# Joining the routing stage with the expert stage, and pacing the expert loop tile by tile

## The chip, the cores and the metric

The kernel runs on one core of one Trainium2 chip. The metric is device time in microseconds of the whole program. Three runs of the kernel before gave 1121.44, 1122.13 and 1122.66 us; the median, 1122.13 us, is the number to compare with. The profiled execution from which all durations here come took 1123.67 us by the same clock, and the span from its first to its last instruction is 1121.9 us.

## The reference, cut to what matters

There are 4096 tokens of 128 features (16 sequences of 256). The program is four blocks, each followed by a layer norm: a state-space block with a memory, a mixture of experts (layer 0), an attention block, and a second mixture of experts (layer 1). The change touches the two mixtures alone. What they compute, with tensors cut to the essentials:

```python
# layer 0: one expert a token, 8 experts, hidden width 256
logits = xf @ router_w                       # xf: layer-normed tokens, [4096, 128]
top_idx = argmax(logits); top_score = sigmoid(max(logits))
xe = xf * where(top_idx == e, top_score, 0)  # for each expert e
routed += (silu(xe @ gate_w[e]) * (xe @ up_w[e])) @ down_w[e]
shared = (silu(xf @ sh_gate) * (xf @ sh_up)) @ sh_down
out = hidden + routed + shared               # then x = layernorm(x + out)

# layer 1: the same with top_k = 2 experts a token, gates sigmoid(top scores)
out = shared(x) + sum over the two chosen experts of expert(x * gate)
```

## The kernel before, in words

For each layer the program runs `ffn_tokens` (tokens normed and turned, logits), then `route`, then `experts`. Each is a block: at its end all engines meet, so nothing of the next stage starts before the last engine is through.

`route` (from L970) is nearly all VectorE. For each choice `c` (one in layer 0, two in layer 1) it marks each token's best expert in `OH[c]`, TensorE counts the marks by two matmuls of 256 columns (L1053, L1054), and a chain of small VectorE operations (L1011 to L1032) turns counts into `POS`, the row of each token in a list sorted by expert, padded to tiles of 128 rows. Five more (L1034 to L1040) write into `TEX`, eight tiles to a number, the expert of each tile. Each operation waits for the one before it.

`experts` has three parts that overlap.

- The shared expert. Tokens go in 8 units of 512 over two halves of PSUM (`SLOTS = 2`): four gate and up matmuls (L1296), silu on ScalarE (L1257), the product on VectorE (L1192), down matmuls (L1304), the sum into `ACC` on VectorE (L1199). TensorE and ScalarE run this as a loop of 4 turns.
- The sorting out and back. VectorE scales rows by their gate (`scaled`, L1182), and GpSimd's queue scatters them, 32 indirect DMAs a choice (`send`, L1152), to the sorted list in DRAM. After the expert loop GpSimd scatters each finished tile back by token (`give`, L1158), 40 DMAs a choice. In layer 1 GpSimd issues all 64 sends, and then all 80 gives, in that order.
- The tile loop, over 40 tiles a choice in turns of 8 (`FLOW`), one of the 8 PSUM banks a tile. SyncE loads tiles (L1126) once all 32 sends of the choice have landed. A turn on TensorE is 8 transposes (L1320), then gate and up of 8 tiles (L1325), then down of 8 tiles (L1331). VectorE follows in the same three sweeps: copies of the turned rows (L1213), 8 products (L1216), 8 output copies (L1226) into `OG`, a ring of 32 tiles which is the memory of `ZS[0]`. ScalarE does silu (L1274) and copies the weights of a tile four ahead (L1264). A slot of `OG` is written again only when its give has landed. At the last turn of layer 1 VectorE also adds the rows of the first choice to `ACC` (L1228).

The tail takes 4 groups of 8 tiles: load by token (L1138), add, statistics (L1240, L1246), power on GpSimd (L1164), a product (L1168), 8 scalings on ScalarE (L1283), and in layer 1 the store (L1145). Two slots of the small arrays are shared by the groups in turn.

Of the kernel before, what the change touches and what calls it, by code (L numbers as in the profile page):

```python
# [969 lines left out]
def route(nc, sb, ps, sem, k, layer, choices):  # L970

    OH = [sb(f"OH{c}", [P, NE, NT]) for c in range(choices)]
    EQ = sb("EQ", [P, NE, NT])
    MX = [sb(f"MXR{c}", [P, NT]) for c in range(choices)]
    FI = sb("FI", [P, NT])
    CI = sb("CI", [P, NE, NT])
    ENDS, NTL, START, OFF, ZERO = (sb(n, [P, NE]) for n in ("ENDS", "NTL", "START", "OFF", "ZERO"))
    GT = sb("GT", [P, NE, NT])
    POSF = sb("POSF", [P, NE, NT])
    POS1 = sb("POS1", [P, NT])  # L980
    TE = sb("TE", [1, TILES, NE - 1])
    TEF = sb("TEF", [1, TILES])
    TED = sb("TED", [1, TILES // FLOW])
    s_link, s_mx, s_sig, s_oh, s_cnt, s_done = (sem(n) for n in (
        "route_links", "best_logit", "route_tanh", "experts_marked", "counted", "routed"))
    with nc.Block() as block:
        @block.vector
        def _(dve):
            link = Links(dve, s_link)
            link(nc.vector.memset(ZERO[:], 0.0))  # L990
            rev = k.c("eight").unsqueeze(2).broadcast_to((P, NE, NT))
            for c in range(choices):
                nc.vector.tensor_reduce(MX[c][:], k.LOG[:].rearrange("p e n -> p n e"), AX_X, ALU.max).then_inc(s_mx, 1)
                dve.wait_ge(s_mx, c + 1)
                best = MX[c][:].unsqueeze(1).broadcast_to((P, NE, NT))
                link(nc.vector.tensor_tensor(EQ[:], k.LOG[:], best, ALU.is_equal))

                link(nc.vector.tensor_tensor(EQ[:], EQ[:], rev, ALU.mult))
                link(nc.vector.tensor_reduce(FI[:], EQ[:].rearrange("p e n -> p n e"), AX_X, ALU.max))
                nc.vector.tensor_tensor(OH[c][:], rev, FI[:].unsqueeze(1).broadcast_to((P, NE, NT)),  # L1000
                                        ALU.is_equal).then_inc(s_oh, 1)
                if c + 1 < choices:
                    dve.wait_ge(s_oh, c + 1)
                    link(nc.vector.scalar_tensor_tensor(k.LOG[:], OH[c][:], -BIG, k.LOG[:], ALU.mult, ALU.add))
            for c in range(choices):
                dve.wait_ge(s_sig, c + 1)
                nc.vector.tensor_scalar(k.GATE[:, c], k.GATE[:, c], 0.5, 0.5, ALU.mult, ALU.add)
                dve.wait_ge(s_cnt, c + 1)
                within = ps[:, 1024 * c:1024 * c + 256].rearrange("p (e n) -> p e n", e=NE)
                total = ps[:, 1024 * c + 512:1024 * c + 768]  # L1010
                link(nc.vector.tensor_tensor_scan(CI[:].rearrange("p e n -> p (e n)"), k.c("ones2"), total, 0.0,  # L1011
                                                  ALU.mult, ALU.add))

                link(nc.vector.tensor_copy(ENDS[:], CI[:, :, NT - 1]))
                nc.vector.tensor_copy(OFF[:, 0:1], ZERO[:, 0:1])
                link(nc.vector.tensor_copy(OFF[:, 1:NE], ENDS[:, 0:NE - 1]))
                link(nc.vector.tensor_tensor(ENDS[:], ENDS[:], OFF[:], ALU.subtract))

# [45 lines left out]
def experts(nc, sb, ps, sem, dram, k, layer, choices):  # L1064
# [49 lines left out]
    with nc.Block(no_gpsimd_drain=True) as block:  # L1114
        @block.sync
        def _(sp):
            if layer == 0:
                load_projections(sp, dram, k)
            for c in range(choices):
                sp.wait_ge(s_in[c], 16 * NT)  # L1120
                for j in range(flow):
                    for p in range(FLOW):
                        if c or j:
                            sp.wait_ge(s_xc[p], c * flow + j)
# [1045 lines left out]
```

## Time and profile before

| what | us |
|---|---|
| median of three runs | 1122.13 |
| the profiled execution, by the same clock | 1123.67 |
| its span, first to last instruction | 1121.9 |
| layer 0: first routing operation to the last normed row | 384.6 to 542.9 |
| layer 1: first routing operation to the end | 883.1 to 1121.9 |
| TensorE matmuls busy, whole span | 878.9 |
| VectorE busy, whole span | 724.6 |
| GpSimd busy, whole span | 480.2 |

Times in the rows further down are microseconds from the start of the span. "PE" is TensorE's matmuls and "PEld" its weight loads, DVE is VectorE, ACT ScalarE, POOL GpSimd, SP SyncE. A q behind a name is the engine's sequencer. An indirect DMA of GpSimd shows as busy time of POOL, since it makes the descriptors. The granted clock of TensorE is given as a share of 2.4 GHz: 1.00 is 2.4 GHz, 0.50 is 1.2 GHz.

### The profile page before, as it was taken

What the parts mean: (1) busy time and instruction counts of PE and PEld (TensorE: products, weight loads), DVE (VectorE), ACT (ScalarE), POOL (GpSimd) and SP (SyncE); (2) the same over time, 40 slices, a digit from 0 to 9 for tenths busy, and PEclk for the clock granted to TensorE, in tenths of its full rate; (3) what the DMA queues carried; (4) which work ended last, traced back from release to release, by engine and by line L of the source; (5) the groups of instructions that cost most, each with busy time, mean ns of one, the idle gap of its engine ahead of it and who ended that gap; (6) DMA issues with size and microseconds to landing.
All of it is one profiled execution on the core that took longest, in us unless ns stands there. A gap on an engine that the chain in (4) does not pass through costs nothing. (4 is left out here: it accounts for less than half of the span.)

```text
span 1121.9 us, 25343 instructions
## 1 busy us (share of the span) xinstructions
PE 878.9 (78%) x8664; PEld 691.3 (62%) x8665; DVE 724.6 (65%) x1923; ACT 508.7 (45%) x1052; POOL 480.2 (43%) x665
## 2 busy tenths in 40 slices
PE   1679999999985778991557888888887678999930
PEld 0667888878864745991335555555555535999930
DVE  6358998889974544664476677777751455566635
ACT  0345544455431123561643566666664123466514
POOL 3102221122222065464434676667521057777763
PEclk9689999999985589996675999999997579999975
DMA  8060000000000011223344322323100012343515
GB/s 288 0 284 1 1 0 0 0 0 0 0 0 0 1 49 57 73 76 96 51 145 98 60 47 51 54 60 56 36 4 1 0 37 68 90 109 92 165 50 145
DMA packets 62379, 65.89 MB, mean 59 GB/s; under 512 B 12160, under 2 KB 54016, under 8 KB 61248
## 3 DMA queue, kind: packets, MB, share of 16 engines
q1 hardware_dynamic: 49504, 44.59, 14.9%
q0 software_dynamic: 12800, 20.31, 6.5%
q8 instruction: 46, 0.75, 0.3%
q14 instruction: 29, 0.24, 0.1%
HBM read 27.61 MB, written 24.23 MB: 46 GB/s over the span
## 5 line engine op out<-in xcount | busy, mean ns | idle before, releaser
L1687 DVE TENSOR_REDUCE attention_MXA<-ps 128x4 f32<-128x1024 f32 x128 | 154.9, 1222 | 58.0 <-PE ps L1841 57.6
L1754 ACT ACTIVATE XNT<-ps 128x512 f32<-128x512 f32 x256 | 140.9, 596 | 82.2 <-PE ps L1844 80.7
L1158 POOL DMA_INDIRECT by_token<-experts_ZS,experts_ID x120 | 115.9, 966 | 61.4 <-issue 34.5
L1152 POOL DMA_INDIRECT sorted<-experts_ZS,POS x96 | 95.0, 990 | 105.6 <-DVE experts_ZS L1182 79.1
L1518 POOL DMA_DIRECT2D ROWS<-QK x184 | 103.6, 566 | 45.7 <-POOLq L1380 18.6
L1832 PE MATMUL ps<-ROWS 50*128 50x256 bf16 x512 | 107.0, 289 | 17.0 <-PEq L1380 11.7
L1325 PE MATMUL ps<-experts_XGT,experts_WC 128*128 128x128 f32 x960 | 112.7, 279 | 0.0
L1325 PEld LDWEIGHTS ps<-experts_XGT,experts_WC 128*128 128x128 f32 x960 | 109.9, 194 | 1.0
L1836 PE MATMUL ps<-ROWS 53*128 53x256 bf16 x512 | 102.9, 279 | 0.8 <-ACT XNT L1754 0.5
L1841 PE MATMUL ps<-SI,DL 64*128 64x64 bf16 x1024 | 99.1, 196 | 0.0
L1844 PE MATMUL ps<-SI,DL 64*128 64x64 bf16 x1024 | 95.2, 192 | 0.0
L1841 PEld LDWEIGHTS ps<-SI,DL 64*128 64x128 bf16 x1024 | 87.4, 100 | 5.8
L1844 PEld LDWEIGHTS ps<-SI,DL 64*128 64x128 bf16 x1024 | 84.2, 97 | 3.3
L1216 DVE TENSOR_TENSOR experts_HG<-experts_SG,ps 128x256 f32<-128x256 f32 x120 | 50.6, 421 | 53.6 <-ACT experts_SG L1274 51.2
L1870 PE MATMUL ps<-XNT,attention_VSA 128*9 128x256 f32 x1024 | 69.9, 392 | 18.1 <-DVE attention_YAA L1695 16.9
L435 POOL TENSOR_TENSOR mamba_YSQ<-mamba_YSQ 128x256 f32<-128x256 f32 x16 | 11.8, 737 | 164.5 <-ACT mamba_YSQ L663 164.4
L1832 PEld LDWEIGHTS ps<-ROWS 50*128 50x128 bf16 x512 | 47.9, 96 | 54.2 <-issue 30.3
L1274 ACT ACTIVATE experts_SG<-ps 128x256 f32<-128x256 f32 x120 | 45.7, 381 | 74.6 <-PE ps L1325 74.6
L1296 PE MATMUL ps<-XNT,W 128*128 x128 | 61.1, 633 | 22.9 <-PEq L882 22.9
L1264 ACT ACTIVATE experts_WC<-W 128x512 f32 x120 | 74.1, 625 | 4.7 <-issue 4.3
L1296 PEld LDWEIGHTS ps<-XNT,W 128*128 128x128 f32 x128 | 25.5, 205 | 54.0 <-issue 54.0
L736 PE MATMUL ps<-XNT,W 128*128 (+4 forms) x256 | 58.0, 380 | 0.0
(297 smaller groups left out, 2138.5 us busy)
## 6 DMA issues: line engine op xcount, KB each, us to landing
sorted<-Z SPq DMA_DIRECT2D x3, 2580.0 KB, 15.2
experts_XG<-sorted SPq DMA_DIRECT2D x120, 64.5 KB
ROWS<-QK SPq DMA_DIRECT2D x200, 32.0 KB
ROWS<-QK POOLq DMA_DIRECT2D x184, 32.0 KB, 3.4
W<-w SPq DMA_DIRECT2D x2, 2304.0 KB, 9.6
experts_ZS<-by_token SPq DMA_DIRECT2D x8, 512.0 KB, 6.7
WD<-wd SPq DMA_DIRECT2D x2, 1152.0 KB, 13.2
out<-X SPq DMA_DIRECT2D x4, 512.0 KB, 3.2
```

The source lines that it names most:

```text
L1152: nc.gpsimd.indirect_dma_start(out=xs[c], out_offset=bass.IndirectOffsetOnAxis(ap=k.POS[:, c, n:n + 1], axis=0), in_=ZS[c][:, n], in_offse ...
L1158: nc.gpsimd.indirect_dma_start(out=ys[c], out_offset=bass.IndirectOffsetOnAxis(ap=ID[:, g:g + 1], axis=0), in_=OG[:, g % RING, 0:D], in_of ...
L1264: nc.scalar.activation(WC[:, p % KEPT_W], W1[:, bass.ds(which[p], 1), :].rearrange("p a f -> p (a f)"), ACT.Copy).then_inc(s_wc, 1)
L1296: last = nc.tensor.matmul(ps[:, 2048 * p + 512 * i:2048 * p + 512 * i + 512], W1[:, NE, i * P:i * P + P], k.XNT[:, bass.ds((turns * p + j) ...
L1325: last = nc.tensor.matmul(bank(p, i * P, i * P + P), WC[:, p % KEPT_W, i * P:i * P + P], XGT[:, p], start=True, stop=True)
L1518: engine.dma_start(k.RW[r:r + AD, i, p, :, at], k.QK[64 * hh:64 * hh + 64, i, PAIRS[c][i], cols]).then_inc(s, 16)
L1687: nc.vector.tensor_reduce(MX[:, p].rearrange("p t (b a) -> p b t a", b=2)[:, :, :, m], ps[:, 1024 * (m % 2):1024 * (m % 2) + 1024].rearran ...
L1754: nc.scalar.activation(PR[:, h // 4 % 2, other % 4], bank(1, h), ACT.Exp, scale=BASE[other % 2]).then_inc(s_ex, 1)
L1832: nc.tensor.matmul(o1, k.RW[r1, 0, p1, i1 // 2, x1 * T + t * P:x1 * T + t * P + P], k.RW[r1, 1, p1, i1 // 2, x1 * T:x1 * T + T], start=Tru ...
L1836: nc.tensor.matmul(o2, k.RW[r2, 1, p2, h2 // 2, x2 * T + t * P:x2 * T + t * P + P], k.RW[r2, 0, p2, h2 // 2, x2 * T:x2 * T + T], start=Tru ...
L1841: last1 = nc.tensor.matmul(o1[:, at:at + HROWS], k.DL[d1, 0, m], k.SI[d1, i1 // 2], start=False, stop=(m == 1))
L1844: last2 = nc.tensor.matmul(o2[:, at:at + HROWS], k.DL[d2, 1, m], k.SI[d2, h2 // 2], start=False, stop=(m == 1))
```

## The change

1. `route` is gone as a stage. Its operations stand in `experts`: those of the first choice ahead of the shared expert's second part; in layer 1 those of the second choice between parts 6 and 9 of it. GpSimd waits for `s_pos` before the sends of a choice, and TensorE and ScalarE for `s_tex` before they read `TEX`.
2. The shared expert goes in 16 parts of 256 tokens over three stages of PSUM of two banks each, and the counts have the two banks left. TensorE issues the next part's gate and up ahead of this one's down. All its loops are written out.
3. The tile loop has 39 tiles a choice (the most that can hold rows). It is written out, and paced: in step `i` TensorE turns tile `i+2`, does gate and up of tile `i`, and down of tile `i-2`. VectorE copies out tile `i-3`, multiplies tile `i-1`, keeps the turned rows of tile `i+2`. One semaphore serves a whole kind of step.
4. In layer 1 the adds of the first choice lie one to a step in the last 8 steps.
5. The tail has groups of 8, 8, 8, 4 and 4 tiles. Of the last, ScalarE scales two tiles and VectorE two.

The diff, cut to its core:

```diff
+AHEAD, BEHIND = 2, 2
+USED = (B * T - P) // P + NE
+TAIL = [(0, 8), (8, 8), (16, 8), (24, 4), (28, 4)]
+PARTS = 2 * UNITS
+STAGES = 3
+SECOND_BEST, SECOND_COUNT, SECOND_PLACE = 6, 6, 8
...
     def give(c, i):
-                g = c * TILES + i
-                pool.wait_ge(s_og[i % FLOW], c * flow + i // FLOW + 2)
+                g = c * USED + i
+                pool.wait_ge(s_og, g + 1)
...
             for c in range(choices):
+                pool.wait_ge(s_pos, c + 1)
                 for n in range(NT):
                     send(c, n)
...
+            best(0)
+            gate(0)
+            scaled(0, 0)
+            hidden(0)
+            place(0)
+            tile_experts(0)
+            for u in range(1, PARTS):
+                accumulated(u - 1)
+                hidden(u)
+                if u < chunks:
+                    scaled(0, u)
+                if choices > 1 and u == SECOND_BEST:
+                    best(1)
+                if choices > 1 and u == SECOND_PLACE:
+                    gate(1)
+                    place(1)
+                    tile_experts(1)
+                if choices > 1 and u >= SECOND_PLACE:
+                    scaled(1, u - SECOND_PLACE)
+            accumulated(PARTS - 1)
...
+            for g in range(AHEAD):
+                rows_kept(g)
+            for i in range(tiles + BEHIND + 1):
+                if i > BEHIND:
+                    out_rows(i - BEHIND - 1)
+                if 0 < i <= tiles:
+                    products(i - 1)
+                if i + AHEAD < tiles:
+                    rows_kept(i + AHEAD)
+                if choices > 1 and tiles - chunks <= i < tiles:
+                    first_choice(i - tiles + chunks)
...
+            dve.wait_ge(s_plink, len(TAIL))
+            for t in range(n // 2, n):
+                last = nc.vector.tensor_scalar(X[:, a + t, :], ACC[:, a + t, :], MV[:, p, t, 0:1], MV[:, p, t, 1:2],
+                                               ALU.subtract, ALU.mult)
...
+            for g in range(-KEPT_W, tiles):
+                if g >= 0:
+                    act.wait_ge(e_gu, g + 1)
+                    nc.scalar.activation(SG[:, g % FLOW], bank(g % FLOW, 0, FF), ACT.Silu).then_inc(e_si, 1)
+                ahead = g + KEPT_W
...
+                if ahead < tiles:
+                    weights(ahead, which)
...
+            for u in range(PARTS):
+                gate_up(u)
+                if u == 0:
+                    count(0)
+                if u >= 1:
+                    down(u - 1)
+                if choices > 1 and u == SECOND_COUNT + 1:
+                    count(1)
+            down(PARTS - 1)
...
+            def turned(g):
+                p = g % FLOW
+                pe.wait_ge(s_ld[p], 16 * (g // FLOW + 1))
+                if g >= FLOW:
+                    pe.wait_ge(s_og, g - FLOW + 1)
+                nc.tensor.transpose(bank(p, 0, P), XG[:, p, 0:D], k.c("ident")).then_inc(s_xt, 1)
...
+            for g in range(AHEAD):
+                turned(g)
+            for i in range(tiles + BEHIND):
+                if i + AHEAD < tiles:
+                    turned(i + AHEAD)
+                if i < tiles:
+                    expert_gate_up(i)
+                if i % USED == 0 and i < tiles:
+                    pe.wait_ge(s_tex, i // USED + 1)
+                if i >= BEHIND:
+                    g = i - BEHIND
...
+                    expert_down(g, which)
```

How it moves instructions. First VectorE at the start of the expert work in layer 0. Before, these rows stand from the end of the route stage (`POS`, `TEX`) to the first products of the shared expert (`HS`), with two branches where a stage ends and the next begins:

```order
L1032 CAST POS<-route_POS 128x32
L1034 TENSOR_TENSOR route_TE<-route_START,C 1x280
L1036 TENSOR_REDUCE route_TEF<-route_TE 1x40
L1038 TENSOR_TENSOR route_TEF<-route_TEF,C 1x40
L1039 TENSOR_REDUCE route_TED<-route_TEF 1x5
L1040 CAST TEX<-route_TED 1x5
L986 UNCONDITIONAL_BRANCH
L1179 UNCONDITIONAL_BRANCH
L1186 COPY experts_ZS<-TID 128x32
L1182 TENSOR_TENSOR experts_ZS<-XF,GATE 128x4x128 x2
L1192 TENSOR_TENSOR experts_HS<-experts_SS,ps 128x1024
```

Now the marks (`OH`), the token column, the first scaling and the first product stand ahead of the chain that ends in `POS`:

```order
L1132 TENSOR_TENSOR experts_OH<-C,experts_FI 128x256
L1136 COPY experts_ZS<-TID 128x32
L1138 TENSOR_SCALAR GATE<-GATE 128x32
L1118 TENSOR_TENSOR experts_ZS<-XF,GATE 128x4x128
L1180 TENSOR_TENSOR experts_HS<-experts_SS,ps 128x512
L1146 SCALAR_TENSOR_TENSOR experts_CI<-C,ps 128x256
```

The first rows are scaled and the first part of the shared expert is multiplied before `POS` is made; GpSimd's first send follows `POS` at once, without an end of stage between.

Second, TensorE in the tile loop. Before, one turn of eight tiles begins like this (`TEX` read, eight transposes, then gate and up of one tile after the other, later the downs):

```order
L1314 TENSOR_LOAD TEX
L1314 ISA x2
L1318 ISA
L1320 MATMUL ps<-C,experts_XG 128x128 x8
L1323 ISA
L1325 MATMUL ps<-experts_XGT,experts_WC 128x128 x4
L1323 REGISTER_ALU
L1325 MATMUL ps<-experts_XGT,experts_WC 128x128 x4
```

Now one step of the loop, with the read of `TEX` that comes in one step of eight:

```order
L1358 MATMUL ps<-C,experts_XG 128x128
L1365 MATMUL ps<-experts_XGT,experts_WC 128x128 x4
L1391 TENSOR_LOAD TEX
L1391 ISA x2
L1373 REGISTER_ALU
L1373 ISA
L1373 MATMUL ps<-WD,experts_HG 128x128
L1373 ISA
L1373 MATMUL ps<-WD,experts_HG 128x128
```

One transpose, four gate and up matmuls and two down matmuls alternate, each kind for another tile. The number of matmuls a tile is the same.

Third, VectorE in the tile loop. Before, of one turn the last kept rows, the eight products and the eight output copies:

```order
L1212 COPY experts_ID<-experts_XG 128x1
L1213 COPY experts_XGT<-ps 128x128
L1216 TENSOR_TENSOR experts_HG<-experts_SG,ps 128x256 x8
L1226 COPY experts_ZS<-ps 128x128 x8
L1212 COPY experts_ID<-experts_XG 128x1
```

Now one step and the start of the next:

```order
L1227 COPY experts_ZS<-ps 128x128
L1219 TENSOR_TENSOR experts_HG<-experts_SG,ps 128x256
L1213 COPY experts_ID<-experts_XG 128x1
L1214 COPY experts_XGT<-ps 128x128
L1227 COPY experts_ZS<-ps 128x128
```

An output tile for GpSimd comes out once a step instead of eight in a burst.

## Rows read from the trace of the kernel before

**Rows 1.** Windows: window, length, PE, PEld, DVE, ACT, POOL busy (instructions), clock, DMA.

```profile
968.00:1071.00 103.00, 103.00 (x916) 102.23 (x915) 65.96 (x282) 60.83 (x140) 78.23 (x82) 1.00 0.40 114
```

**Rows 2.** Timeline, layer 1, GpSimd and VectorE: start, us, engine, line, operation [idle before].

```profile
883.13 0.07 DVE L990 MEMSET route_ZERO<- 128x8 f32 x1 [0.34 <-PEq L908]
905.14 1.31 POOL L1152 DMA_INDIRECT sorted<-experts_ZS,POS  x1 [43.75 <-DVE experts_ZS L1182]
1088.61 0.96 POOL L1158 DMA_INDIRECT by_token<-experts_ZS,experts_ID  x1 [0.30 <-issue]
```

**Rows 3.** Timeline, layer 0, the routing and the first shared unit.

```profile
384.58 0.07 DVE L990 MEMSET route_ZERO<- 128x8 f32 x1 [0.34 <-PEq L908]
389.42 0.69 DVE L1011 TENSOR_TENSOR_SCAN route_CI<-C,ps 128x256 f32<-128x256 f32 x1 [2.07 <-PE ps L1054]
394.78 0.18 DVE L1032 CAST POS<-route_POS 128x32 uint32<-128x32 f32 x1
396.25 0.16 DVE L1040 CAST TEX<-route_TED 1x5 int32<-1x5 f32 x1
398.37 9.79 PE L1296 MATMUL ps<-XNT,W 128*128 x16 [8.98 <-PEq L882]
412.41 7.03 PE L1296 MATMUL ps<-XNT,W 128*128 x16
```

**Rows 4.** Timeline, layer 0: sends, first transposes, last give.

```profile
398.51 1.36 POOL L1152 DMA_INDIRECT sorted<-experts_ZS,POS  x1 [32.21 <-DVE experts_ZS L1182]
421.68 0.68 DVE L1182 TENSOR_TENSOR experts_ZS<-XF,GATE 128x512 f32<-128x512 f32 x1
421.73 1.46 POOL L1152 DMA_INDIRECT sorted<-experts_ZS,POS  x1 [0.30 <-issue]
...
439.84 0.96 POOL L1152 DMA_INDIRECT sorted<-experts_ZS,POS  x1 [0.30 <-issue]
449.65 1.25 PE L1320 MATMUL ps<-C,experts_XG 128*128 128x128 f32 x8 [3.21 <-issue]
515.14 0.96 POOL L1158 DMA_INDIRECT by_token<-experts_ZS,experts_ID  x1 [0.30 <-issue]
```

**Rows 5.** DMA issues: tensor, queue, count, KB, median us to landing.

```profile
out<-X SPq DMA_DIRECT2D x4, 512.0 KB, 3.2
sorted<-experts_ZS,POS POOLq DMA_INDIRECT x96, 2.3
C<-qscale SPq DMA_DIRECT2D x1, 64.0 KB, 2.2
```

**Rows 6.** Chain that ended last, layer 1: start, us, what.

```profile
953.09 2.24 issue
955.33 1.16 PE ps L1320 x8
956.49 8.85 PE ps L1325 x64
...
1051.95 7.26 PE ps L1325 x64
1059.20 3.57 PE ps L1331 x32
1062.78 0.87 PE ps L1320 x8
```

**Rows 7.** Timeline, the tail of layer 1.

```profile
1111.81 1.64 POOL L1164 TENSOR_TENSOR experts_MV<-experts_MV,POWER 128x8 f32<-128x8 f32 x1 [1.65 <-DVE experts_MV L1249]
1113.76 3.18 ACT L1283 ACTIVATE X<-ACC,experts_NB,experts_MV 128x128 f32<-128x128 f32 x8 [0.38 <-POOL experts_NB L1168]
```

**Rows 8.** Groups of instructions by line: busy us, mean ns | idle before.

```profile
L1216 DVE TENSOR_TENSOR experts_HG<-experts_SG,ps 128x256 f32<-128x256 f32 x120 | 50.6, 421 | 53.6 <-ACT experts_SG L1274 51.2
L1274 ACT ACTIVATE experts_SG<-ps 128x256 f32<-128x256 f32 x120 | 45.7, 381 | 74.6 <-PE ps L1325 74.6
```

**Rows 9.** The power on two columns: ns min, median, max.

```profile
L456 POOL TENSOR_TENSOR RSTD<-mamba_MV,POWER x16: 698/704/722, 121.8 to 356.1; 128x2 f32 x14, 128x2 f32<-128x2 f32 x2
```

More of the change, by code:

```diff
@@ L1279, in _ @@
-            for g in range(GROUPS):
+            for g in range(-KEPT_W, tiles):
[3 more added lines that the diff above has]
+                ahead = g + KEPT_W
+                if ahead % USED == 0 and ahead < tiles:
+                    act.wait_ge(s_tex, ahead // USED + 1)
+                if ahead % USED % FLOW == 0 and ahead < tiles:
+                    which = experts_of(ahead // USED, ahead % USED // FLOW)
+                if ahead < tiles:
+                    weights(ahead, which)
@@ new lines, in gate_up, with down @@
+            def gate_up(u):
+                if u >= STAGES:
+                    pe.wait_ge(s_acc, u - STAGES + 1)
+                for i in range(4):
+                    last = nc.tensor.matmul(stage(u, T * i, T * i + T), W1[:, NE, i * P:i * P + P],
+                                            k.XNT[:, T * u:T * u + T], start=True, stop=True)
+                last.then_inc(s_gu, 1)
+            def down(u):
+                pe.wait_ge(s_h, u + 1)
+                for t in range(2):
+                    for f in range(2):
+                        last = nc.tensor.matmul(stage(u, P * t, P * t + P), HS[:, u % STAGES, f, P * t:P * t + P],
+                                                WD[:, NE, f], start=(f == 0), stop=(f == 1))
+                last.then_inc(s_dn, 1)
@@ new lines, in count @@
+            def count(c):
+                pe.wait_ge(s_oh, c + 1)
+                oh = OH[c][:].rearrange("p e n -> p (e n)")
+                nc.tensor.matmul(counts(c, 0, 256), k.c("ahead"), oh, start=True, stop=True)
+                nc.tensor.matmul(counts(c, 256, 512), k.c("ones"), oh, start=True, stop=True).then_inc(s_cnt, 1)
+            for u in range(PARTS):
+                gate_up(u)
[5 more added lines that the diff above has]
+                    count(1)
@@ new lines, in expert_down @@
+            def expert_down(g, which):
+                p, one = g % FLOW, which[g % USED % FLOW]
+                pe.wait_ge(e_h, g + 1)
+                for f in range(2):
+                    last = nc.tensor.matmul(bank(p, 2 * P, 3 * P), HG[:, p, f * P:f * P + P],
+                                            WD[:, bass.ds(one, 1), f].rearrange("p a f -> p (a f)"),
+                                            start=(f == 0), stop=(f == 1))
+                last.then_inc(e_dn, 1)
+            for g in range(AHEAD):
+                turned(g)
```

395 lines of the change are left out of this document (166 added, 229 removed).

## The prediction

> **What bounds the kernel now.** I first split the span by stage, then asked of each stage which engine never rests there. In the window over layer 1's tile loop TensorE is busy 103.00 of 103.00 us at clock 1.00 [rows 1]. That looks like the bound, and in layer 0 it is. In layer 1 it is not. GpSimd's timeline runs from its first send at 905.14 to its last give at 1088.61, and it holds 64 sends and 80 gives: 183.5 us, or 1.283 us each [rows 2]. A give is 0.96 us and the idle ahead of it 0.30, so 1.26 us each is simply what it costs. GpSimd has no real gap in layer 1: its first send and its count of DMAs set the end. The chain of waits names TensorE, because it enters GpSimd's queue only where a wait was last satisfied; a reader must lay the two beside each other.
>
> In layer 0 there are 32 sends, at 398.51 to 439.84, and TensorE starts its tiles only at 449.65 [rows 4]. A tile costs a turn over eight: 7.26 + 3.57 + 0.87 = 11.70 us, 1.4625 a tile [rows 6]. GpSimd at 1.26 is quicker than that, but output tiles come in bursts of eight, so its last give starts at 515.14 [rows 4].
>
> **The start of each layer.** Before, sends wait for all of the routing and for the end of the stage. The change sets the first send behind `POS` of the first choice alone. Routing starts at 384.58, VectorE begins to wait for the counts at 389.42 - 2.07 = 387.35, and the chain from the scan to `POS` takes 394.96 - 389.42 = 5.54 us. The new counts stand behind TensorE's first part of the shared expert, which is a quarter of the sixteen instructions of a turn: 7.03 / 4 = 1.76 us at the high clock. The first turn took 9.79 instead of 7.03, so a start after little work runs at the low level [rows 3]; I take 3.5 us. So: TensorE begins at about 384.9, is through at 388.4, counts until 390.5 (2.07, the wait in [rows 3]), and `POS` is there at 396.05. VectorE's token column, first scaling (0.68 [rows 4]) and half product fit under the counting. First send 396.1 instead of 398.51 in layer 0. In layer 1 the same 11.6 us after 883.13 gives 894.7 instead of 905.14, since there it no longer waits for the second choice's chain: 10.4 us earlier. If the counts run at the high clock it is 1 us better in each layer; a late start of a written-out program, 1 us worse.
>
> **Layer 0.** Sends keep their 41.3 us from first to last (439.84 - 398.51), so the last starts at 437.4. It lands 2.3 us later, and a 64 KB load takes 2.2 [rows 5]: first transpose at 441.9, where it was 449.65. Can the shared expert be done by then? Before, TensorE's work ended at 449.65 - 3.21 = 446.4. It now starts 13.5 us earlier (384.9 against 398.37), pays 2.1 for the counts and stalls while VectorE is in the chain: VectorE is away from 390.5 to 398.7 (5.54, then 1.6 for the tile experts [rows 3], then about 1.0 for a sum and a product), and TensorE has two parts up and one down, 4.5 us, to do. That is 3.7 us idle, and up to 2.8 us of low clock behind it (9.79 - 7.03). In all 438.7 to 441.5: just hidden behind the sends.
>
> The loop then costs 39 x 1.4625 = 57.0 us. Filling and draining it I put at 2.5 us: a copy ahead, and silu 0.38, product 0.42 [rows 8], half a microsecond of down, a copy and the handoffs behind. The last give starts at 441.9 + 59.5 = 501.4, not 515.14: 13.7 us earlier. Of this 7.7 is the start, 1.5 the fortieth tile, 4.5 the end of the bursts.
>
> Is 1.4625 kept when the steps alternate? Per tile VectorE is busy 65.96 / 70.4 = 0.94 us, ScalarE 0.86, GpSimd 1.26, all under 1.46 (70.4 tiles in 103 us [rows 1]). A product needs silu 0.38 and 0.42 after gate and up; its down comes a step and more later, about 2.4 us, so 0.5 us of queueing on ScalarE or VectorE stays hidden. I take no loss. Below nothing is excluded: TensorE had no gap. Above, the reads of `TEX` are the risk (first rival).
>
> **Layer 1.** GpSimd: first send 894.7, then the old 183.5, less two gives (2.5), plus 1.5 because the second routing now runs on VectorE beside the sends. Last give at 1077.2, not 1088.61: 11.4 us earlier. The 1.5 comes from one row: a send took 1.46 instead of 0.96 beside a two-input operation of VectorE [rows 4]. With some ten such wide operations in the second routing, a third of them striking, it is 1.5; none 0, all about 5. Here the Trainium skill ("SBUF — State Buffer", Practical consequences) would say otherwise: `tensor_tensor` does not lock GpSimd out of writing descriptors, copies and `tensor_scalar` in two-port modes do. By that rule the term is about 0 and the sum 1.5 less; this row speaks against it.
>
> TensorE must stay ahead. It begins at about 883.5 instead of 905.1, that is 21.6 earlier, and pays about 19.5: counts 3.1, the stall of layer 0 3.7, the second marking 2.5, the second chain 4.6, low clock twice 5.6. So the tiles begin near 951 (the old work ended at 953.09 [rows 6]), and the last is out at 951 + 78 x 1.4625 + 2.5 = 1067.6. It has 9.6 us to spare, 0.12 a tile. The adds of the first choice in the last eight steps make VectorE late there by 3 us at most, within this cover; without it they would cost that.
>
> **The tail.** The last power starts at 1111.81 and takes 1.64 on eight columns; on two it took 0.70 [rows 7, 9]; on four I put 1.0. But there are still two slots: VectorE may not write the last group's averages before ScalarE is through with the third group, at 1113.76 - 0.38 = 1113.38. From there 0.7 for averages, 1.0 power, 0.3 product, and two scalings of 0.4 each: 1116.3, where the kernel before ends at 1116.94 [rows 7]. So only 0.6 us a layer (0 if the power costs as on eight columns, 1 if as on two). In layer 1 the last store is half as large: between 3.2 and 2.2 us [rows 5], I take 0.5.
>
> **Sum.** 13.7 + 0.6 + 11.4 + 0.6 + 0.5 = 26.8 us. The profiled execution took 1123.67 for a span of 1121.9, so it becomes 1096.9; the median lies 1.5 lower: **1095.3 us**. Its own range, from the bounds above, is 1091 to 1100.
>
> **Rivals.**
> A. The loop does not hold 1.46. A read of `TEX` stood between the old shared part and the first transpose, where TensorE idled 2.24 us for nothing visible [rows 6]. Before, later reads hid behind 32 queued down instructions. Now each comes between a tile's gate and up and another's down, which waits for VectorE, so less may be queued. If half of it shows, 1.1 us, layer 0 loses 5.5 and layer 1 11 less its 9.6: 1102. In full: 1119. For it: the gap; against it: downs are ready half a microsecond early.
> B. GpSimd is held more in both layers: all wide operations strike, and scalings too. Some 16 more strikes of 0.5 us: 1103. Against it: GpSimd averages only 0.02 us over a plain give [rows 2].
> C. The other side. The handoffs leave TensorE short rests in each step, and the granted clock falls. At the low level a tile costs 2.93 us, as the first turn in layer 1 shows in part: 8.85 against 7.26 [rows 6]. Break-even: 117x - 9.6 = 26.8, x = 0.31 us a tile, so from a fifth of the tiles at low clock the change is slower. With half of them it is 0.73 x 117 - 9.6 = 76 us more: 1171. Against it: the window holds clock 1.00 [rows 1], and no engine but TensorE is full. The Trainium skill has this as a case of its own ("TensorE: Matmul & The Clock Gate", A second HAM failure mode): short idles between groups as PSUM banks are cycled made the clock swing. That is the rule against this change.
>
> **Numbers.** Forecast 0.62, A 0.20, B 0.12, C 0.06. Up to A's half and B in full the range reaches 1108, and 1090 below. This kernel's runs tell 0.2%, 2.2 us, from nothing. All of the forecast and B lie below that, A nearly; C above: faster 0.92, within 0.2% 0.02, slower 0.06.
>
> **What would show it.** First send about 11.6 us after the first routing operation in both layers; 0.96 and 0.30 in nearly all GpSimd rows, none waiting for VectorE in layer 1; first transpose of layer 0 at 441 to 443 with SyncE's load as its releaser; 57 us from there to the last gate and up; clock 1.00 in the loop; in the last group a wait for ScalarE ahead of the averages. Wrong would be gaps of TensorE of one to two microseconds once in eight steps (A), sends above 1.2 us (B), or a clock under 1.00 in the loop (C).

## Result, and the profile after

| | before | after |
|---|---|---|
| median, us | 1121.79 (4 runs, 1121.03 to 1122.66) | 1088.57 (4 runs, 1085.22 to 1089.59) |
| profiled execution / its span | 1123.67 / 1121.9 | 1088.8 / 1085.9 |
| ratio to before | | 0.9698, 95% interval 0.9676 to 0.9721 |

A second measurement gave 1089.33 (5 runs, 1087.05 to 1090.92; ratio 0.9707, 0.9686 to 0.9727). So the change wins 33 us where 26.8 were forecast, and the time lies 1.4 us below the range. By stages of the two profiled executions (forecast: the gains of the sum):

| stretch | before | after | gain | forecast |
|---|---|---|---|---|
| start to layer 0's first routing operation (same code) | 384.6 | 383.7 | 0.9 | 0 |
| layer 0: from there to the last give | 130.56 | 116.61 | 13.95 | 13.7 |
| layer 0: last give to normed X | 27.78 | 27.97 | -0.2 | 0.6 |
| normed X to layer 1's first routing operation (same code) | 340.2 | 334.6 | 5.6 | 0 |
| layer 1: from there to the last give | 205.48 | 191.60 | 13.9 | 11.4 |
| layer 1: last give to normed X | 28.33 | 27.63 | 0.7 | 0.6 |
| normed X to the end of the span | 4.96 | 3.80 | 1.2 | 0.5 |

The window over layer 1's loop answers to [rows 1]; columns as there.

```profile
950.00:1040.00 90.00, 87.80 (x788) 87.61 (x787) 57.18 (x247) 54.22 (x119) 68.66 (x71) 1.00 0.41 115
```

TensorE rests now (2.2 us of 90), at clock 1.00. It rests once, ahead of one transpose, and for a load; the query for its waits in this window has no other line:

```profile
PE ps L1358 <- DMA experts_XG<-sorted: 2.2, 1, 2.2
```

Timeline of layer 0 after, for [rows 3, 4]: first and last send, SyncE's loads, first transpose, last out copy, last give.

```profile
394.99 1.19 POOL L1087 DMA_INDIRECT sorted<-experts_ZS,POS  x1 [29.53 <-DVE POS L1165]
...
434.80 0.96 POOL L1087 DMA_INDIRECT sorted<-experts_ZS,POS  x1 [0.31 <-issue]
437.08 3.17 SPq L1061 DMA_DIRECT2D experts_XG<-sorted  x7
439.01 0.30 PE L1358 MATMUL ps<-C,experts_XG 128*128 128x128 f32 x1 [1.65 <-DMA experts_XG<-sorted]
...
498.91 0.29 DVE L1227 COPY experts_ZS<-ps 128x128 f32<-128x128 f32 x1 [0.88 <-PE ps L1373]
500.31 0.96 POOL L1093 DMA_INDIRECT by_token<-experts_ZS,experts_ID  x1 [0.30 <-issue]
```

The releaser of the first transpose is the load, no longer the old shared expert. The same in layer 1, for [rows 2]:

```profile
873.66 1.13 POOL L1087 DMA_INDIRECT sorted<-experts_ZS,POS  x1 [32.51 <-DVE POS L1165]
...
1042.53 0.29 DVE L1227 COPY experts_ZS<-ps 128x128 f32<-128x128 f32 x1 [0.88 <-PE ps L1373]
...
1054.47 0.96 POOL L1093 DMA_INDIRECT by_token<-experts_ZS,experts_ID  x1 [0.30 <-issue]
```

GpSimd starts 10.79 us after the routing began (862.87) and never pauses; TensorE's last tile is copied out 11.9 us ahead of GpSimd's last give in this profile (8.2 in a later one, experiment 5). The end of the tail, for [rows 7]:

```profile
1075.90 4.72 ACT L1312 ACTIVATE X<-ACC,experts_NB,experts_MV 128x128 f32<-128x128 f32 x12 [0.77 <-POOL experts_NB L1103]
...
1079.17 0.38 DVE L1262 BATCH_NORM_AGGREGATE experts_MV<-experts_BN 128x2 f32<-128x6 f32 x4 [1.78 <-ACT X L1312]
...
1079.90 1.01 POOL L1099 TENSOR_TENSOR experts_MV<-experts_MV,POWER 128x4 f32<-128x4 f32 x1 [2.28 <-DVE experts_MV L1265]
1080.95 0.60 DVE L1268 TENSOR_SCALAR X<-ACC,experts_MV 128x128 f32<-128x128 f32 x2 [1.12 <-POOL experts_MV L1099]
```

The forecast wait of the last averages for ScalarE is there (1.78 us), and the power on four columns takes the estimated 1.0.

### The profile page after: what moved, and what is told of

Same layout as the page of the kernel before. It is cut to its first block and busy times, and to the rows that moved or that the text cites. A ratio compares the mean times of both kernels' runs of the same rounds, so it can differ in the third digit from the quotient of the medians.

```text
span 1085.9 us, 25341 instructions
## 1 busy us (share of the span) xinstructions
PE 871.3 (80%) x8753; PEld 713.2 (66%) x8753; DVE 720.2 (66%) x1949; ACT 503.7 (46%) x1052; POOL 478.6 (44%) x666
## 5 line engine op out<-in xcount | busy, mean ns | idle before, releaser
L1093 POOL DMA_INDIRECT by_token<-experts_ZS,experts_ID x117 | 113.5, 970 | 51.9 <-DVE experts_ZS L1227 32.7
L1365 PE MATMUL ps<-experts_XGT,experts_WC 128*128 128x128 f32 x936 | 125.2, 277 | 0.2 <-DVE experts_XGT L1214 0.2
L1365 PEld LDWEIGHTS ps<-experts_XGT,experts_WC 128*128 128x128 f32 x936 | 115.2, 194 | 0.5 <-DVE experts_XGT L1214 0.5
L1901 PE MATMUL ps<-SI,DL 64*128 64x64 bf16 x1024 | 98.0, 196 | 0.0
L1904 PE MATMUL ps<-SI,DL 64*128 64x64 bf16 x1024 | 93.7, 190 | 0.0
L1227 DVE COPY experts_ZS<-ps 128x128 f32<-128x128 f32 x117 | 34.2, 292 | 62.1 <-PE ps L1373 59.0
L1373 PE MATMUL ps<-WD,experts_HG 128*128 x468 | 71.2, 275 | 1.1 <-DVE experts_HG L1219 1.1
L1325 PE MATMUL ps<-XNT,W 128*128 128x256 f32 x256 | 67.8, 413 | 1.3 <-PEq L908 1.3
L1373 PEld LDWEIGHTS ps<-WD,experts_HG 128*128 128x128 f32 x468 | 61.5, 192 | 1.5 <-issue 1.5
```

Of the source, the lines that this page charges most:

```text
L1093: nc.gpsimd.indirect_dma_start(out=ys[c], out_offset=bass.IndirectOffsetOnAxis(ap=ID[:, g:g + 1], axis=0), in_=OG[:, g % RING, 0:D], in_of ...
L1325: last = nc.tensor.matmul(stage(u, T * i, T * i + T), W1[:, NE, i * P:i * P + P], k.XNT[:, T * u:T * u + T], start=True, stop=True)
L1365: last = nc.tensor.matmul(bank(p, i * P, i * P + P), WC[:, g % KEPT_W, i * P:i * P + P], XGT[:, p], start=True, stop=True)
L1373: last = nc.tensor.matmul(bank(p, 2 * P, 3 * P), HG[:, p, f * P:f * P + P], WD[:, bass.ds(one, 1), f].rearrange("p a f -> p (a f)"), start ...
L1901: last1 = nc.tensor.matmul(o1[:, at:at + HROWS], k.DL[d1, 0, m], k.SI[d1, i1 // 2], start=False, stop=(m == 1))
L1904: last2 = nc.tensor.matmul(o2[:, at:at + HROWS], k.DL[d2, 1, m], k.SI[d2, h2 // 2], start=False, stop=(m == 1))
```

## Experiments

All start from the changed kernel unless said. "Start" is a layer's first routing operation. Undisturbed, the last give stands 116.6 to 116.8 us after the start in layer 0 and 191.2 to 192.4 in layer 1 (three profiles).

**1. The unchanged stages.** Both kernels again, and both with fills behind layer 0's tail:

```diff
+            if layer == 0:
+                for _ in range(14):
+                    link(nc.vector.memset(OG[:, 0:16, 0:D], 0.0))
```

> The kernel before, unedited. Beside the forecast of 1095.3 the changed kernel came 6.7 us earlier, and 5.4 of them lie in the stretch from the end of layer 0's normed X to the first routing operation of layer 1, whose code is the same in both: 338.5 us before, 333.1 after, at a granted clock of .81 against .89 in one 40 us window. Theory 1 (the state of the clock when the stage begins): the length of this stretch is a matter of the execution, and repeats of one kernel scatter by some us; here anything from 333 to 340. Theory 2 (something that the change left behind, in the placing of tiles or in the program's loading): the kernel before always shows 338.5 within 0.5.

> The changed kernel, unedited. Theory 1: the stretch between the two expert stages scatters, 333 to 340. Theory 2: it shows 333.1 within 0.5 again. Both: the two expert stages (first routing operation to normed X) repeat within 0.5 us each, 144.6 and 219.2.

> The changed kernel with fourteen linked fills of VectorE (some 14 us in all) behind layer 0's last normed X, ahead of the unchanged stages, so that these begin about where they began in the kernel before. Theory 1, if the phase of the clock's rise counts: the stretch behind the fills is longer or shorter than 333.1 by some us, perhaps 338 as in the kernel before, which began it at that time. Theory 2: 333.1 behind the fills, and the whole is longer by just the fills.

> The kernel before with the same fourteen fills at the same place. Theory 1: its stretch of 338.5 changes by some us and the whole does not grow by the fills' own time. Theory 2: 338.5 behind the fills.

A fill with its link took 2.26 us, so the delay was 31.6 us, not 14. From TensorE's first matmul of the attention stage to the routing of layer 1: kernel before 338.5, again 336.5, behind the fills 334.4; changed kernel 333.1, again 331.1, a third time 331.9, behind the fills 334.7. In the eleven edited kernels below, where this code is the same, it took 331.1 to 336.4. The windows of this stretch, of the kernel before, the changed one, and turns8_late_back, in this order:

```profile
544.70:883.20 338.50, 274.47 (x4576) 186.28 (x4576) 213.75 (x325) 193.22 (x361) 169.04 (x329) 0.89 0.27 55
```

```profile
529.80:862.90 333.10, 270.62 (x4577) 185.13 (x4577) 213.73 (x325) 193.01 (x361) 169.09 (x329) 0.90 0.28 56
```

```profile
538.10:869.20 331.10, 268.14 (x4577) 184.05 (x4577) 213.65 (x325) 193.08 (x361) 169.55 (x329) 0.91 0.27 56
```

VectorE, ScalarE and GpSimd are busy the same in all three; TensorE's matmuls shrink from 274.5 to 268.1 us as the granted clock goes from .89 to .91. Theory 2 fell: behind the fills the two kernels differ by 0.3 us where they had differed by 5.4, so the code does not account for the 5.4. The length goes with the granted clock, but its mean alone does not give it: at .90 the stretch took 333.1 (changed), 334.4 (before, behind the fills) and 336.5 us (before, again). Why the kernel before came out long twice when not delayed stays open. The other unchanged stretch, from the start of the span to layer 0's routing, moves too: 380.7 to 385.4 us in the 18 profiles of this case.

**2. Forty tiles.** `USED = TILES`.

> The changed kernel with 40 tiles a choice instead of 39. Layer 0 is held by TensorE: one tile more, 1.46 us, so the last give starts 118.2 us after the first routing operation instead of 116.7. Layer 1 is held by GpSimd: two gives more, 2.5 us, 194 instead of 191.4. Rival: if TensorE held layer 1, two tiles more would be 2.9 us, hard to tell from 2.5 here, but its last out copy would stand close to the last give and not 12 us ahead.

Last give 118.2 and 194.4 us after the start; in layer 1 the last out copy is 9.4 ahead of it. Both as expected. In layer 1 the two added gives (2.5 us by GpSimd's rate) and the two added tiles (2.9 by TensorE's) are too close to be told apart by the last give alone; that GpSimd holds the layer is read from the 9.4 us.

**3. The loop in turns of eight.** TensorE and VectorE issue, over blocks of up to eight tiles:

```diff
+            for a in range(0, tiles, FLOW):
+                block_of = range(a, min(a + FLOW, tiles))
+                for g in block_of:
+                    turned(g)
+                for g in block_of:
+                    expert_gate_up(g)
...
+                    expert_down(g, which)
```

> The changed kernel with the tile loop back in turns of eight (eight transposes, eight gates and ups, eight downs), all else kept, so routing stays joined. My theory: in layer 0 the last out copies come in a burst of up to eight and GpSimd's gives trail behind, so the last give is about 4.5 us later, 121.2 us after the first routing operation instead of 116.7; in layer 1, where GpSimd is busy all the time, nothing: 191.4. Rival: the paced order brought nothing, since the first transposes of a turn hide the drain of the last one and 39 tiles end in a turn of seven: both unchanged within 1 us. Other rival: the paced loop had also sped up TensorE's turns: layer 0 later by over 8 us.

Layer 0: 122.1, 5.3 later than 116.8. The first send came 10.9 us after the start here; in the profiles with that first send (tail_four and tail_slots below, same loop as the changed kernel) the last give stands at 116.0 to 116.1, so like with like it is 6.0. The timeline of VectorE and GpSimd shows the burst: the last copy is out at 499.82, five gives are still due.

```profile
499.82 0.29 DVE L1227 COPY experts_ZS<-ps 128x128 f32<-128x128 f32 x1 [0.15 <-PE ps L1372]
...
505.60 0.96 POOL L1093 DMA_INDIRECT by_token<-experts_ZS,experts_ID  x1 [0.30 <-issue]
```

Layer 1 came at 196.3, which no theory had. TensorE's waits in its loop name a load:

```profile
PE ps L1357 <- DMA experts_XG<-sorted: 5.5, 1, 5.5
```

The load of the first choice's rows (2 MB) stood in SyncE's queue ahead of the last seven tiles'. Moved behind them:

```diff
-                    if c and i == USED - FLOW:
+                    if c and i == USED - 1:
```

> The tile loop in turns of eight again, now with the load of the first choice's rows behind the last tile's load instead of ahead of the last seven. In turns8 TensorE stood 5.5 us for a tile's load behind those 2 MB, and the clock was 0.72 in those 12 us. Theory (that stall alone made layer 1 later there): the last give of layer 1 is back at 191.4 to 192 us after the first routing operation, so the pacing is worth 5.3 us in layer 0 and nothing in layer 1. Rival (turns themselves cost in layer 1): 194 to 196.5.

Layer 1's last give is at 191.7, within the undisturbed 191.2 to 192.4; layer 0 at 123.3, 6.5 later than paced. So the pacing is worth 6.0 to 6.5 us in layer 0. In layer 1 it is worth at most 0.5 when the load stands behind the tiles. Where the changed kernel has it, ahead of the last seven tiles, the paced loop lost only 2.2 us of its lead to that load (the one wait in the window of the result), while the turns made the last give 3.9 us later than the 192.4 of the profile with the same first send (11.3 us after the start).

**4. The first send.** Both choices routed first:

```diff
-SECOND_BEST, SECOND_COUNT, SECOND_PLACE = 6, 6, 8
+SECOND_BEST, SECOND_COUNT, SECOND_PLACE = 1, 1, 2
-                pool.wait_ge(s_pos, c + 1)
+                pool.wait_ge(s_pos, choices)
```

> The changed kernel, in layer 1 with both choices routed before the first send (second marking, counting and placing in steps 1 and 2 of the shared expert, sends wait for both). Theory (GpSimd holds layer 1 and its first send sets the end): first send about 12 us later than 10.8 after the first routing operation, and the last give later by the same 12 us, 203.5 instead of 191.4. If the second routing beside the sends cost GpSimd 1.5 us, as I had forecast, then the stretch from first send to last give is 179.3 here; if it costs nothing, 180.8 as before. Rival (TensorE's loop sets the end): last give unchanged or later by less than 3.

First send 24.4 us after the start, 13.6 later; last give 203.9, 12.3 later than in the profile above. The first send sets the end, less 1.4 us: the stretch from one to the other is 179.4 instead of 180.8. That is my forecast's number, and it is not my forecast's cause. GpSimd's lines in layer 1 (min/median/max ns, first and last start), of the changed kernel and then of this one:

```profile
L1087 POOL DMA_INDIRECT sorted<-experts_ZS,POS x64: 954/958/1255, 873.7 to 954.6; - x64
L1093 POOL DMA_INDIRECT by_token<-experts_ZS,experts_ID x78: 954/958/1425, 955.8 to 1054.5; - x78
```

```profile
L1087 POOL DMA_INDIRECT sorted<-experts_ZS,POS x64: 954/958/1132, 889.3 to 970.0; - x64
L1093 POOL DMA_INDIRECT by_token<-experts_ZS,experts_ID x78: 954/958/1142, 971.3 to 1068.7; - x78
```

The sends, beside which the second routing ran or did not, took 80.9 (81.3 in two more profiles) and 80.7: the routing cost 0.2 to 0.6. The gives took 98.6 (98.2 and 98.6) and 97.4. Six gives are longer than 1 us in the changed kernel, one here; they lie beside VectorE's adds of the first choice, of which there are eight in both kernels.

**5. TensorE's lead in layer 1.** The fourth gate-up matmul of a tile is issued twice:

```diff
+                nc.tensor.matmul(bank(p, 3 * P, 4 * P), WC[:, g % KEPT_W, 3 * P:4 * P],
+                                 XGT[:, p], start=True, stop=True).then_inc(e_gu, 1)
```

> The changed kernel with one of a tile's four gate and up instructions done twice. That is a fifth of a microsecond of TensorE more in each tile (1.46 for seven instructions, 0.21 each). Layer 0, held by TensorE: 39 x 0.21 = 8.2 us later, last give at 124.9. Layer 1, held by GpSimd with TensorE 11.9 us ahead at the end: 78 x 0.21 = 16.4, less 11.9, so 4.5 us later, 196. Rival 1 (TensorE holds both): 16.4 in layer 1. Rival 2 (steps have slack in them, since the engines hand over to each other): well under 8.2 in layer 0.

Last give 125.5 in layer 0 (8.8 later) and 198.1 in layer 1. The last out copy there starts 196.7 us after the start, 17.0 later than in the profile of the result: 15.0 of this is the loop (132.0 us from the first transpose to the last out copy, where it was 117.0), 2.0 a later first transpose. The give follows the copy by 1.4 us. The lead in the profile of the result was therefore 11.9 less 1.4 = 10.5, and 17.0 - 10.5 = 6.5 is what arrived.

The lead itself is no fixed number. In after_timed, the same kernel again, the loop took the same 117.0 us, but its first transpose came 67.3 us after the start instead of 62.6, and the last out copy only 8.2 us ahead of the last give (184.3 and 192.4). The windows from the start to the first transpose, of the profile of the result and of after_timed:

```profile
862.90:925.50 62.60, 49.73 (x264) 43.87 (x264) 43.99 (x105) 13.37 (x23) 39.66 (x40) 0.91 0.17 51
```

```profile
861.80:929.10 67.30, 54.55 (x264) 47.50 (x264) 44.08 (x105) 13.37 (x23) 42.94 (x43) 0.83 0.17 50
```

The same 264 matmuls took 54.6 us instead of 49.7 at a granted clock of .83 instead of .91. VectorE's last copy with the doubled matmul:

```profile
1071.63 0.29 DVE L1227 COPY experts_ZS<-ps 128x128 f32<-128x128 f32 x1 [0.88 <-PE ps L1374]
```

**6. Does VectorE hold up the sends?** In steps 9 to 14 of layer 1's shared expert, three times each, the one or the other:

```diff
+                        rlink(nc.vector.tensor_tensor(EQ[:], OH[0][:], OH[1][:], ALU.mult))
+                        rlink(nc.vector.tensor_copy(EQ[:], OH[0][:]))
```

> The changed kernel with 18 more two-input operations of VectorE (128x256, 0.42 us each, results unused) beside layer 1's sends, three in each of six steps of the shared expert. Read is the stretch from the first to the last of the 64 sends, 80.9 and 81.3 us in two profiles of the changed kernel. Theory of my forecast (a wide two-input operation holds up GpSimd, a third of them striking for 0.5): 3 us more. The Trainium skill (SBUF — State Buffer, Practical consequences) would have it 0, and the 0.2 to 0.5 that the stretch lost beside the second routing would give 0.5 at most. The waits of 11.9 us that TensorE had in hand in layer 1 shrink by the 9 us that VectorE is away, but the last give does not move for that.

> The same 18 places with a copy of the same shape in place of the two-input operation. By the Trainium skill (SBUF — State Buffer, Practical consequences) copies may hold GpSimd's descriptor writing for their whole length: at 0.2 to 0.4 us each and every one of them striking, up to 7 us more on the sends; a third of them, about 2. If copies are as harmless here as the small ones beside the sends seem to be: under 0.5 us more.

The 64 sends start over 82.7 us with the two-input operations and 81.8 with the copies. Like is compared with like by the first send, since the sends then meet VectorE's other work at nearly the same times. With the two-input form it came 11.3 us after the start, and five profiles with the same 11.3 have 81.3 to 81.4: with the 18 operations the sends took 1.2 to 1.4 us longer. With the copies it came at 10.8, where two profiles have 80.9 and 81.6: 0.2 to 0.9 longer, which is little against the 0.7 between those two. With the two-input form:

```profile
929.36 0.68 DVE L1118 TENSOR_TENSOR experts_ZS<-X,GATE 128x512 f32<-128x512 f32 x1
...
929.54 1.33 POOL L1087 DMA_INDIRECT sorted<-experts_ZS,POS  x1 [0.30 <-issue]
929.97 1.34 DVE L1210 TENSOR_TENSOR experts_EQ<-experts_OH 128x256 f32<-128x256 f32 x3
...
932.27 0.68 DVE L1118 TENSOR_TENSOR experts_ZS<-X,GATE 128x512 f32<-128x512 f32 x1
...
932.44 1.34 POOL L1087 DMA_INDIRECT sorted<-experts_ZS,POS  x1 [0.30 <-issue]
```

With the copies:

```profile
912.76 0.68 DVE L1118 TENSOR_TENSOR experts_ZS<-X,GATE 128x512 f32<-128x512 f32 x1
912.82 1.46 POOL L1087 DMA_INDIRECT sorted<-experts_ZS,POS  x1 [0.30 <-issue]
913.36 1.00 DVE L1210 COPY experts_EQ<-experts_OH 128x256 f32<-128x256 f32 x3
```

What the long sends have in common is the scaling (L1118, itself a two-input operation). In all 18 profiles a send that starts 0.05 us into a scaling takes 1.46 to 1.47 us, 0.13 into it 1.39, 0.18 into it 1.33, 0.28 into it 1.23, 0.47 into it 1.05, and from 0.6 on the plain 0.96: later by as much, shorter by as much. (The first send of a layer takes longer than that by some 0.2 us, and two sends that started 0.01 and 0.02 into a scaling took 0.96.) The rows above lie on this line, though two-input operations follow the first scaling, nothing the second, and copies the third. Of the four sends of 1.33 to 1.56 us in the stretch with the two-input operations, only the one of 1.56, which started 0.28 into a scaling, is longer than the scaling explains, by 0.3. What the added two-input operations cost by themselves is 0.3 in that send and 0.1 in one that met no scaling; the rest of the 1.2 to 1.4 us is that of sends which met the scalings at another moment than in the undisturbed kernel. Beside the 18 copies every send lies on the line. The Trainium skill (SBUF — State Buffer, Practical consequences) infers that `tensor_tensor` leaves descriptor writing alone; the scalings speak against it, by up to 0.5 us where a send starts early in one. Its rule that copies can hold it did not show with these copies of 0.31 us.

**7. The tail.** Four groups, the last by ScalarE alone (`TAIL = [(0, 8), (8, 8), (16, 8), (24, 8)]`, VectorE's scaling removed); and five groups with a slot each:

```diff
-    BN = sb("BN", [P, SLOTS, FLOW, 6])
+    BN = sb("BN", [P, TSLOTS, FLOW, 6])
...
-                p = g % SLOTS
+                p = g % TSLOTS
```

> The changed kernel with the old tail: four groups of eight, the last scaled by ScalarE alone. From the first add of the tail to the last normed X it is 20.8 us in layer 0 and 20.5 in layer 1 with five groups. Theory (the fifth group's averages wait for a slot, which gives back nearly all that the smaller group saves): 20.98 here, as in the kernel before, so the five groups are worth 0.2 to 0.5 a layer. The last store of layer 1 is twice as large: 1.15 us from there to the end of the span more than 3.8. Rival (the tail's gain was masked by something else of the change): more than 1 us longer than with five groups.

> The changed kernel with five slots for the tail's statistics instead of two, so that no group waits for ScalarE to be through with an earlier one (1.85 and 1.78 us of VectorE ahead of the last averages). Theory: that wait goes, but ScalarE's twelve scalings ahead of the last two end 1.5 us after the wait did, so the end comes only 0.6 us earlier in each layer: 20.2 and 19.9 us from first add to last X. Rival (the wait was the whole of it): 1.8 us earlier, 19.0 and 18.7. Other rival (powers on GpSimd take longer beside VectorE's statistics, 1.4 against 1.0): less than 0.3.

From the tail's first add to the last X: 20.8 and 20.5 us with five groups, 21.4 and 21.0 with four, 20.6 and 20.3 with a slot each. From X to the end of the span: 3.8, 4.7 and 4.25. So in these profiles five groups are worth 0.5 a layer, and the smaller last store 0.9. In layer 1 the value repeats: with five groups and two slots it is 20.5 in eleven profiles and 20.8 in one. In layer 0 it repeats less well: the same five groups took 20.8 in nine profiles, but 20.5 with forty tiles and 21.4 in both runs with turns of eight, for which no run shows a reason. The slots remove the 1.8 us wait and give 0.2, and from X to the end of the span it then takes 0.45 longer. ScalarE in that tail never rests, and it starts later, since GpSimd's product took 0.74 beside an add:

```profile
1075.44 0.69 DVE L1254 TENSOR_TENSOR ACC<-ACC,experts_ZS 128x512 f32<-128x512 f32 x1
1075.44 0.74 POOL L1104 TENSOR_TENSOR experts_NB<-experts_NM,experts_MV 128x8 f32<-128x8 f32 x1
...
1076.22 5.49 ACT L1313 ACTIVATE X<-ACC,experts_NB,experts_MV 128x128 f32<-128x128 f32 x14 [1.26 <-POOL experts_NB L1104]
```

**8. Two ideas for a further gain.** Counting ahead of the shared expert, and besides it a tail of six groups:

```diff
+                if u == 0:
+                    count(0)
                 gate_up(u)
...
-            hidden(0)
             place(0)
+            hidden(0)
```

```diff
+TAIL = [(0, 8), (8, 8), (16, 4), (20, 4), (24, 4), (28, 4)]
+BY_DVE = {4: 2, 5: 4}
+TSLOTS = len(TAIL)
```

> The changed kernel with the first choice counted ahead of the shared expert's first part on TensorE, and VectorE's first product behind the placing. The counts then wait for the marks alone: the scan began 2.4 us after the marks were made and can begin 1.4 after. First send 10.4 to 10.8 becomes 9.5 to 9.9 in layer 1, 11.3 becomes 10.4 in layer 0. If the first send sets the end of layer 1 one to one, its last give is 0.9 earlier. In layer 0 the shared expert ended 1.7 us ahead of the first transpose; if the later start of its first part uses that up, layer 0 gains less than 0.9. Rival: TensorE starts cold on the counts and they take longer by what the wait is shorter: no change.

> A version that may beat both: count_first, and a tail in six groups (8, 8, 4, 4, 4, 4 tiles) with a slot each, where VectorE scales half of the fifth group and all of the sixth. In tail_slots ScalarE ran 14 scalings without a rest (5.49 us), so it was ScalarE and not the slot wait that set the last X. Here it has two fewer to do, and starts on the third eight's first half as soon as it is through with the second. First add to last X: 20.8 and 20.5 become 18.5 to 19. In all 2 us a layer from the tail and 0.9 a layer from the counts: 5 to 6 us, ratio to the kernel before 0.964 to 0.966 against 0.970 for the changed kernel. Rival (the stores of the last 1 MB bound the end of layer 1, as tail_slots hints, where an earlier X moved the end of the span by nothing): 1 to 2 us less of that.

> The changed kernel, unedited, beside the version above on the same chip: 0.970 of the kernel before, with executions between 1085 and 1090, since the unchanged attention stage lies anywhere between 331 and 338 us in the profiles so far.

Counting first brings nothing: first sends at 10.6 and 10.6, last gives at 116.9 and 191.7. Its timeline shows the rival at work: the two counts take 2.06 us where they took 1.33 behind the shared part (866.42 to 867.75 in the profile after), and VectorE waits. The granted clock was 0.50 throughout them, against a mean of 0.77 in those 1.33 us. TensorE does nothing between the logits and the counts now, and the clock rises to 1.00 only 8.8 us after the start, where it rose at 4.1.

```profile
866.53 1.19 PE L1340 MATMUL ps<-experts_OH,C 128*128 128x256 f32 x2 [3.36 <-DVE experts_OH L1132]
867.52 1.06 PE L1341 MATMUL ps<-experts_OH,C 128*128 128x256 f32 x2
...
868.61 0.69 DVE L1146 TENSOR_TENSOR_SCAN experts_CI<-C,ps 128x256 f32<-128x256 f32 x1 [1.33 <-PE ps L1341]
```

The six groups do shorten the tail: 19.3 in both layers, 1.5 and 1.2 less, with 3.8 from X to the end, so the stores do not bound it. In all 1087.61 us (5 runs, 1084.50 to 1089.56), ratio 0.9691 (0.9668 to 0.9714), against 0.9707 (0.9686 to 0.9727) beside it. The 2.7 us of the tail are in its profile; in the whole the intervals overlap, so it is not shown to beat the changed kernel.

## Why the prediction missed, step by step

- **Unchanged stages (the step that failed).** The sum was set against one profiled execution, and all code outside the change was put at nothing, in the range too. The profiled pair differs there by 6.5 us, 5.4 of it in the attention stage, where experiment 1 shows the length moving with the granted clock and not with the code. The changed stages gained 29.5 us in that pair where 26.8 were forecast; the medians are 33.2 apart, so about 3.7 of the gain lie in unchanged code. Had these stages stood still, the median would have been about 1092, inside the range. How much of the 3.7 is lasting is less sure: the attention stage took 336.5 us on the mean of the three profiles with the code before and 333.8 on the mean of the fifteen with the changed code in some form, and the two sets overlap.
- **First send, layer 1.** Forecast 11.6 us after the start, came 10.8. It depends on when the granted clock rises to 1.00: 2.8 us after the start in after_again, with the first send at 10.4; 4.1 in the profile of the result, at 10.8; 5.3 in after_timed, at 11.3. The forecast took the first part of the shared expert to be all at the low level. That the first send sets the end was right (experiment 4).
- **The second routing beside the sends.** Forecast 1.5, cost 0.2 to 0.6. The row that it was taken from, a send of 1.46 that started 0.05 us into a scaling, is real and recurs (experiment 6). But the scalings were there before too, and the second routing adds few: of the sends beside its own operations one took 1.11 in the profile after and one 1.21 in after_timed; the others took the plain 0.96, unless they met a scaling. In all, GpSimd's stretch was forecast at 182.5 and took 180.8.
- **Layer 0.** 13.7 forecast, 13.95 measured, by two errors that cancel. The first transpose came 9.8 us earlier relative to the start, not 7.7: the sends took 39.8 us, not the old 41.3, and the first one and the load came sooner. From there to the last give it is 61.3 us, not 59.5: the tiles and their drain 59.9 as forecast, but GpSimd is one give behind when the last copy is out, and that give (1.4 us) was left out. The bursts were put at 4.5; undoing the pacing costs 6.0 to 6.5.
- **TensorE's lead in layer 1.** 9.6 forecast, 11.9 seen in one profile and 8.2 in another, by the granted clock ahead of the loop (experiment 5); 1.4 of it is not usable. Right in kind: of the 17.0 us that the doubled matmul added, only 6.5 arrived.
- **Tail.** Five groups are worth 0.5 in layer 1, where 0.6 was forecast. In layer 0 the same pair of kernels shows 0.5 too, within what that stretch moves by itself. The profile after lost it again in layer 0: the first add comes 7.2 us after the last give where it came at 6.8, and the old tail within the new kernel takes 21.4, not 21.0. Neither is explained. The last store was forecast at 0.5 and is worth 0.9.
- **Rivals.** A: no rest of TensorE stands at a read of `TEX`. In the profile after its only rests in the two loops, from the second tile on, are the 2.2 us for a load and 0.55 us ahead of the last downs of each. B: the excess over evenly spaced DMAs of 1.26 us is 3.1 us in layer 1 (180.8 - 141 x 1.26), and was 3.3 before. C: the clock stayed at 1.00 in layer 1's window (in layer 0's loop, 439 to 498, its mean was 0.97), but its condition, short rests in each step, did not arise: the 2.2 us of rest in the window are a single wait. What such rests would do to the clock no run here shows. The clock did matter in the unchanged stages, for which the prediction had no term.

## What to carry to other kernels

Ask for each stage which engine has no gap from its first to its last instruction; its start and its count set the end. Work saved on any other engine (here the paced loop in layer 1) only adds to that engine's lead, and is worth as much as a later stall would otherwise cost: nothing with the load behind the tiles, 3.9 us with it ahead of them. A second profile of the kernel before, or a range that allows for how long unchanged stages at a changing clock take, belongs in the forecast of any change over several hundred microseconds. Moving an operation to where its engine is otherwise idle can cost what it saves: the two counts took 2.06 us at a granted clock of 0.50, and 1.33 behind other matmuls.

## What was not expected of the hardware

- The unchanged attention stage took 331.1 to 338.5 us in 18 profiles; in the three shown above only TensorE's busy time and the granted clock moved.
- The same 264 matmuls ahead of layer 1's loop took 49.7 us in one profile and 54.6 in another, at a granted clock of .91 and .83.
- An indirect DMA of GpSimd took up to 1.47 us instead of 0.96 when it started early in a scaling of VectorE (two inputs, 128x512), by a line that holds in all 18 profiles: 1.46 at 0.05 us into it, 1.23 at 0.28, 1.05 at 0.47, 0.96 from 0.6 on. Beside an add of the same shape it mostly took 1.14 instead. A product of GpSimd on 8 columns took 0.74 instead of 0.20.
- The 2.0 us power on eight columns beside VectorE's statistics takes 1.0 on four columns alone and 1.4 beside them.
